# The fourth chunk's expert blocks in four iterations, and none beside the last group, in a graph layer followed by a routed expert layer

## The chip, the cores and the metric

The kernel runs on one core of one Trainium2 chip. The metric is the device time of one execution in microseconds. One core has five engines that work side by side, each through its own program in order: TensorE (PE, matrix products), VectorE (DVE), ScalarE (ACT), GpSimd (POOL) and SyncE (SP, here only the issuer of transfers). They wait for each other on semaphores. Transfers are issued by SP, ACT and POOL and carried out by 16 DMA engines.

## The reference

Input are 128 graphs of 128 nodes with 256 values each, `x`, and an adjacency `adj`, all float32.

```python
x = x + gnn(layernorm(x), adj)      # per graph: agg = eps*h + adj @ h
                                    # h = agg @ W1 + b1          (256 -> 1024)
                                    # h = silu(rmsnorm(h) * rms_weight)
                                    # out = h @ W2 + b2          (1024 -> 256)
x = x + moe(layernorm(x))           # tokens: 16384 rows of 256
# moe: logits = t @ router_w.T; the 2 largest of 8; softmax weights of these two
#      out = t + sum over the two experts e of weight_e * (gelu(t @ w1[e] + b1[e]) @ w2[e] + b2[e])
```

## The kernel before

**Groups and iterations.** Four graphs are a group; there are 32 (`NG`). Iteration `it` of every engine's `body(it)` computes the graph layer of group `it` (hidden products `hidden(j)` and output products `project(j)`, j = 0 to 7), prepares group it+1 (`nxt`: adjacency turned, aggregation, root mean square of the rows) and finishes group it-1 (`prv`: second layer norm, router logits). Each fp32 product is done as three products of a high and a low part, so ScalarE makes the high part and VectorE the low part of each operand.

**Chunks and blocks.** Groups are gathered into six chunks of 6, 6, 6, 6, 5, 3 groups (`CHUNK_GROUPS`). When a chunk's groups have their logits, the chunk is routed (`route`, `count`, `place_slots`): each token gets two rows in a list that is sorted by expert. GpSimd scatters the tokens there (`scatter`, an indirect DMA of 128 rows; a group has four tiles with two each, so eight scatters; `scatter_halves` cuts a group in two halves of four). SyncE has staged the tokens in SBUF before (`stage_rows`, a ring of three). The list is worked through in blocks of 256 rows (31, 31, 31, 31, 27, 19 blocks, 170 in all): rows loaded (`load_rows`), turned on TensorE (`turn`), first product and gelu (`block_hidden`), second product (`block_out`), stored to `ys` (`store_block`). Each block needs its expert's weights, 512 KB for each of the two products, loaded only where the expert is new (`cond=new`).

**Sums.** A unit is a tile of 128 tokens, four to a group, 128 in all. GpSimd gathers its two expert rows (`gather`, two indirect DMAs of 128 KB, into a ring of four units: the gather of unit u waits for `sum` of unit u-4), VectorE adds them to the residual (`combine(u)`, two instructions, L970 and L973), SyncE loads the residual (`load_res`) and stores the result (`store_group`).

**The planner.** `Plan` (L34 to L222) decides what stands where. From iteration 10 on, a chunk's blocks are spread over the iterations until the next chunk is ready (`run`); `avail` is the iteration in which a chunk's rows are ready: 10, 15, 21, 27, 32, 34. Iteration 32 (`NG`) has no group of its own; 32 to 36 hold the rest of the blocks. `combine`, `front`, `after` and `rest` say in which iteration a group's gathers are issued, which units are added before an iteration's blocks, which behind which block, and which behind the last block. Before: 7, 6, 6, 6, 6 blocks in iterations 27 to 31 (blocks 93 to 123), 14 in iteration 32 (124 to 137), then 8 each; one group summed in each of iterations 15 to 31; units 68 to 75 behind blocks 125 to 132, units from 76 on behind blocks from 144 on; 17 units behind block 169.

**Order on the engines.** An iteration with at least four blocks is a `burst`. In a burst, TensorE does the row scaling of the next group (`rms_rows(n)`, L1508) behind its fourth block's products; this waits for `powr`, a power that GpSimd computes (L721), which waits for `ms2`, the mean squares that VectorE takes behind the block with k = 2. GpSimd's `body` issues in this order: what is left of the last iteration's scatters, the gathers of this iteration's groups, two halves of scatters, the power, two more halves, the powers for the layer norms. The last block of an iteration gets its second product early in the next one (`late_out`).

**Held weights.** From block 132 (`HELD`) on, all experts' second weights are kept in SBUF (`room`), where the graph layer's weights were. ScalarE issues these eight loads of 512 KB (`hold(e)`, L782), one with each block of iteration 31 and one with each of the first two of iteration 32; the first waits for the last group's products.

## Time and profile before

| | us |
|---|---|
| time, median of 3 runs | 1841.36 |
| lowest and highest | 1836.25, 1846.86 |
| the profiled execution, time | 1843.46 |
| its span, first to last instruction | 1841.5 |
| TensorE busy | 1654.4 (90%) |
| VectorE busy | 1170.4 (64%) |
| ScalarE busy | 1099.9 (60%) |
| GpSimd busy | 630.8 (34%) |
| chain that ended last | PE 57%, DVE 12%, POOL 8%, issue 7%, DMA 7%, ACT 5% |
| mean granted TensorE clock | 0.957 |

A busy time is the union of an engine's instructions, not their sum. The chain is followed back from the last instruction; at each step it goes to what released it. The granted clock is a share of full speed: 1.0 is 2.4 GHz, 0.5 is 1.2 GHz, and a mean between them mixes the two. In the views in order of time, the brackets behind an instruction give how long its engine was idle before it and what ended that; an instruction without brackets followed at once.

### The profile page before, as it was taken

The page shows a single profiled execution, that of the slowest core. Times are in us where ns is not written, and L with a number is a line of the kernel's source. Part 1 is how long each engine was busy: PE and PEld are TensorE (multiplying, and loading weights), DVE is VectorE, ACT ScalarE, POOL GpSimd, SP SyncE. Part 2 cuts the span into 40 slices and gives each one's busy share as a digit, 9 for nine tenths or more (in the row PEclk, how much of TensorE's full clock was granted, in tenths as well). Part 3 has the DMA queues.
Part 4 walks back from the last instruction along what each step waited for, and adds up shares of the span by engine and source line. Part 5 has one row for each costly group of instructions (what it writes and reads, how often), then busy time and mean ns, then how long its engine had stood idle before and what let it go on. Part 6 is the DMA issues. An engine that isn't in the chain of part 4 may idle for free.

```text
span 1841.5 us, 33900 instructions
## 1 busy us (share of the span) xinstructions
PE 1654.4 (90%) x11691; PEld 1526.9 (83%) x11691; DVE 1170.4 (64%) x2599; ACT 1099.9 (60%) x1935; POOL 630.8 (34%) x627
## 2 busy tenths in 40 slices
PE   5999988988999999999999999999999998688880
PEld 4778877877999998999988899998899998678870
DVE  2665656654667756667866667775667775466573
ACT  2576556645776666776776576676676666444440
POOL 0110110362000445122266411137522237337665
PEclk8899999998999999999999999999999999899895
DMA  6164522343544547554665654556665457888995
GB/s 214 49 235 174 183 98 92 133 149 132 171 130 155 180 176 240 153 178 167 230 222 206 219 164 146 183 194 248 217 214 181 146 212 269 292 296 305 338 314 176
DMA packets 189672, 358.25 MB, mean 195 GB/s; under 512 B 20496, under 2 KB 98368, under 8 KB 189376
## 3 DMA queue, kind: packets, MB, share of 16 engines
q1 hardware_dynamic: 163536, 284.74, 46.0%
q0 software_dynamic: 24576, 67.14, 10.6%
q10 hardware_dynamic: 1392, 4.22, 0.7%
q8 instruction: 95, 1.56, 0.3%
q14 instruction: 73, 0.60, 0.1%
HBM read 329.15 MB, written 154.14 MB: 262 GB/s over the span
## 4 chain that ended last, share of the span: by engine, by line
PE 57%; DVE 12%; POOL 8%; issue 7%; DMA 7%; ACT 5%; SPq 2%; ACTq 0%; POOLq 0%; DVEq 0%
PE A L1347 7%; PE A L1349 7%; PE A L1348 7%; POOL xs L682 5%; PE F L1347 4%; PE O L1347 4%; PE F L1349 4%; PE F L1348 4%; PE O L1349 4%; PE O L1348 3%; DMA w_in<-w1d 3%; PE F L1357 3%; PE X L1504 2%; POOL late L696 2%; DMA late<-ys,slot 2%
## 5 line engine op out<-in xcount | busy, mean ns | idle before, releaser
L682 POOL DMA_INDIRECT xs<-late,slot x256 | 262.6, 1026 | 200.8 <-DMA late<-xn2d 101.3
L1347 PE MATMUL O<-room,act_hi 128*128 128x256 f32 x1024 | 303.0, 296 | 20.7 <-DVE act_lo L1175 20.7
L721 POOL TENSOR_TENSOR rrms<-ms,neg_half 128x4 f32<-128x4 f32 x32 | 36.5, 1140 | 805.1 <-DVE ms L1137 805.1
L696 POOL DMA_INDIRECT late<-ys,slot x256 | 257.9, 1007 | 126.5 <-issue 70.8
L1348 PE MATMUL O<-room,act_hi 128*128 128x256 f32 x1024 | 287.8, 281 | 0.0
L1349 PE MATMUL O<-room,act_lo 128*128 128x256 f32 x1024 | 287.7, 281 | 0.0
L1175 DVE TENSOR_TENSOR act_lo<-y,act_hi 128x512 fp32r<-128x512 f32 x256 | 176.6, 690 | 146.3 <-ACT act_hi L798 146.3
L900 ACT ACTIVATE gelu<-F,b_of 128x256 f32<-128x256 f32 x340 | 142.8, 471 | 200.8 <-PE F L1349 171.2
L792 ACT ACTIVATE y<-y,cols 128x512 f32<-128x512 f32 x256 | 183.1, 715 | 91.6 <-DVE y L1170 91.6
L1347 PE MATMUL F<-bT_hi,w_in 128*128 128x256 f32 x680 | 208.3, 306 | 32.6 <-DMA w_in<-w1d 31.0
L1170 DVE SCALAR_TENSOR_TENSOR y<-A,cols,rb 128x512 f32<-128x512 f32 x256 | 190.4, 747 | 68.2 <-PE A L1349 36.0
L1347 PE MATMUL A<-agg_hi,room 128*128 128x512 f32 x512 | 212.0, 414 | 12.1 <-DVE y L1170 12.0
L1347 PEld LDWEIGHTS O<-room,act_hi 128*128 128x128 f32 x1024 | 194.7, 190 | 31.0 <-DVE act_lo L1175 27.2
L1349 PE MATMUL A<-agg_hi,room 128*128 128x512 f32 x512 | 205.9, 402 | 0.0
L1348 PE MATMUL A<-agg_lo,room 128*128 128x512 f32 x512 | 205.7, 402 | 0.0
L956 DVE TENSOR_TENSOR late<-A,b_in 128x512 f32<-128x512 f32 x148 | 102.1, 690 | 150.9 <-PE A L1349 138.1
L1348 PEld LDWEIGHTS O<-room,act_hi 128*128 128x128 f32 x1024 | 196.1, 191 | 2.3
L1349 PE MATMUL F<-bT_hi,w_in 128*128 128x256 f32 x680 | 195.9, 288 | 0.0
L1348 PE MATMUL F<-bT_lo,w_in 128*128 128x256 f32 x680 | 195.8, 288 | 0.0
L1349 PEld LDWEIGHTS O<-room,act_lo 128*128 128x128 f32 x1024 | 194.9, 190 | 0.0
L798 ACT ACTIVATE act_hi<-y 128x512 fp32r<-128x512 f32 x256 | 161.8, 632 | 9.8 <-PE O L1349 1.6
L1347 PEld LDWEIGHTS F<-bT_hi,w_in 128*128 128x128 f32 x680 | 133.4, 196 | 37.7 <-DMA w_in<-w1d 34.1
(174 smaller groups left out, 3975.7 us busy)
## 6 DMA issues: line engine op xcount, KB each, us to landing
w_in<-w1d SPq DMA_DIRECT2D x170, 512.0 KB
w_in<-w2d SPq DMA_DIRECT2D x132, 512.0 KB
xb<-xs SPq DMA_DIRECT2D x170, 256.0 KB, 3.2
ys<-late SPq DMA_DIRECT2D x170, 256.0 KB
b_in<-b2d SPq DMA_DIRECT2D x170, 128.0 KB
x_in<-in_x_dram SPq DMA_DIRECT2D x32, 512.0 KB, 7.4
xn2d<-xn SPq DMA_DIRECT2D x32, 512.0 KB, 4.0
x2d<-x SPq DMA_DIRECT2D x32, 512.0 KB
```

The source lines that it names most:

```text
L682: pool.indirect_dma_start(xs_dram[c % 2], bass.IndirectOffsetOnAxis(ap=slot[:, c % 3, t, k:k + 1], axis=0), xst[:, g % 3, b, :], None).the ...
L696: pool.indirect_dma_start(yg[:, u % 4, k, :], None, ys_dram[c % 3], bass.IndirectOffsetOnAxis(ap=slot[:, c % 3, (g - g0) * GB + b, k:k + 1 ...
L792: act.activation(y[:, J(g, j) % NA, :], y[:, J(g, j) % NA, :], ACT.Silu, scale=rms_w_col[:, j:j + 1]).then_inc(S["silu"], 1)
L798: act.activation(act_hi[:, J(g, j) % NA, :], y[:, J(g, j) % NA, :], ACT.Copy).then_inc(S["act_hi"], 1)
L900: act.activation(gelu[:, f, :], F[1][:, f * BS:(f + 1) * BS], ACT.Gelu, bias=b1_of[:, f, plan.row_of(m):plan.row_of(m) + 1]).then_inc(S["g ...
L956: dve.tensor_tensor(yb[:, n % 2, :, :], src[:, :].rearrange("p (t d) -> p t d", t=BT), b2_in[:, n % 2, :].unsqueeze(1).broadcast_to([P, BT ...
L1170: dve.scalar_tensor_tensor(out=y[:, J(g, j) % NA, :], in0=A[j % 2][:, :], scalar=b1_col[:, j:j + 1], in1=rb[:, :], op0=ALU.add, op1=ALU.mu ...
L1175: dve.tensor_tensor(act_lo[:, J(g, j) % NA, :], y[:, J(g, j) % NA, :], act_hi[:, J(g, j) % NA, :].bitcast(F32), ALU.subtract).then_inc(S[" ...
L1347: pe.matmul(dst, hi, m_hi, start=start, stop=False, skip_group_check=True)
L1348: pe.matmul(dst, hi, m_lo, start=False, stop=False, skip_group_check=True)
L1349: return pe.matmul(dst, lo, m_hi, start=False, stop=stop, skip_group_check=True)
L1357: mm = pe.transpose(F[0][:, c * BS + t * P:c * BS + (t + 1) * P], xb[:, m % 2, t, c * P:(c + 1) * P], ident[:, :])
```

## The change

The planner gives the last iteration with a group of its own (31) no blocks (the weight in `room` is 0 there), and spreads the fourth chunk's 31 blocks over iterations 27 to 30. It lets iterations 28 and 29 sum two groups each (`two`) and sums none in iteration 31. In iteration 32 twelve units are added behind the first blocks (`TAIL_EARLY`) instead of eight, and the later ones start at block 146 (`TAIL_AGAIN`, and the new condition on `m`). In iteration 31 SyncE stages the rows before it stores the sums, and GpSimd issues all of that iteration's scatters at once, ahead of what follows. In every iteration with blocks and scatters, three halves instead of two stand ahead of GpSimd's power. The wait for a chunk's scatters moves into `load_rows`. ScalarE issues the eight held loads with blocks 124 to 127, two each.

```diff
-TAIL_EARLY = 8
-TAIL_AGAIN = 20
+TAIL_EARLY = 12
+TAIL_AGAIN = 22
@@ Plan.__init__
-                room = [1 if i < NG else FREE for i in range(it, later[0])]
-                k = -(-left * room[0] // sum(room))
+                room = [(i < NG - 1) if i < NG else FREE for i in range(it, later[0])]
+                k = -(-left * room[0] // sum(room)) if left else 0
...
-            u = list(range(GB * g, GB * g + GB))
-            self.combine[it] = self.res_first[it] = [g]
-            if it < NG:
-                self.front[it], u = u[:2], u[2:]
+            if it == NG - 1:
+                break
+            two = self.avail[-3] < it < NG - 2
+            u = list(range(GB * g, GB * (g + 1 + two)))
+            self.combine[it] = self.res_first[it] = list(range(g, g + 1 + two))
+            self.front[it], u = u[:2], u[2:]
...
-            self.store_end[it] = [g]
-            g += 1
+            self.store_end[it] = self.combine[it]
+            g += 1 + two
...
-                if u < GB * NG and n >= last_of[self.chunk_of_group[u // GB]] + GATHER_LAG:
+                if u == GB * NG:
+                    break
+                m = last_of[self.chunk_of_group[u // GB]]
+                if n >= m + GATHER_LAG or self.it_of[m] < NG - 1:
@@ SyncE
             def load_rows(n):
+                if n < plan.chunks[plan.chunk_of[n]][2] + 2:
+                    chunk_rows(n)
...
+                if it == NG - 1:
+                    for g in plan.scatter[it]:
+                        stage_rows(g)
                 if 0 <= q < NG - 1:
                     store_sums()
...
                 for n in plan.rows_first(it):
-                    chunk_rows(n)
                     load_rows(n)
...
-                if it < NG:
+                if it < NG - 1:
                     for g in plan.at(plan.scatter, it):
                         stage_rows(g)
@@ GpSimd, body
-                for g, ts in (scatter_halves(q)[4 if burst(q) else 0:] if q < NG else []):
+                for g, ts in (scatter_halves(q)[4 if burst(q) else 0:] if q < NG - 1 else []):
...
-                if it == NG:
+                if it >= NG - 1:
                     for g, ts in halves:
                         scatter(g, ts)
...
-                    for g, ts in halves[:2]:
+                    for g, ts in halves[:3]:
...
-                    for g, ts in halves[2:4]:
+                    for g, ts in halves[3:4]:
@@ ScalarE, body
-                    if it == NG - 1:
-                        hold(k)
                     if it == NG:
-                        hold(len(plan.run[NG - 1]) + k)
+                        hold(2 * k)
+                        hold(2 * k + 1)
@@ VectorE, body
-                if prv and not burst(q):
+                if prv and not burst(q) and gnn:
                     shift_sums(q)
```

## Rows read from the trace of the kernel before

**Rows 1.** Page, busy tenths in 40 slices: TensorE.

```profile
PE   5999988988999999999999999999999998688880
```

**Rows 2.** By stage: us, busy PE PEld DVE ACT POOL, clock, DMA, GB/s.

```profile
372.00:404.00 32.00, 26.43 (x153) 22.66 (x152) 15.22 (x34) 16.79 (x30) 21.41 (x21) 0.89 0.43 156
1392.00:1417.00 25.00, 24.65 (x191) 23.50 (x190) 18.33 (x38) 15.95 (x28) 9.61 (x9) 1.00 0.58 168
1467.90:1519.50 51.60, 51.19 (x384) 48.24 (x383) 37.42 (x86) 36.39 (x64) 18.80 (x19) 1.00 0.63 222
1519.50:1547.70 28.20, 26.96 (x183) 24.23 (x181) 17.41 (x38) 19.40 (x31) 21.94 (x22) 1.00 0.65 237
1547.70:1576.00 28.30, 21.69 (x162) 20.63 (x160) 14.26 (x30) 11.12 (x22) 22.00 (x23) 0.94 0.90 315
1576.00:1585.00 9.00, 0.08 (x1) 0.00 (x0) 0.69 (x1) 0.00 (x0) 0.65 (x1) 0.63 1.01 356
1585.00:1630.00 45.00, 35.03 (x247) 33.42 (x247) 22.85 (x51) 21.70 (x44) 7.70 (x8) 0.85 0.84 298
1680.00:1795.00 115.00, 93.24 (x690) 89.89 (x688) 75.74 (x141) 50.31 (x98) 73.67 (x70) 0.91 0.94 325
```

**Rows 3.** Order of time: start us, length, what; two gelus, outs 144 and 169.

```profile
1462.73 0.84 ACT L900 ACTIVATE gelu<-F,b_of 128x256 f32<-128x256 f32 x2 [0.84 <-PE F L1349]
1466.04 0.84 ACT L900 ACTIVATE gelu<-F,b_of 128x256 f32<-128x256 f32 x2 [0.84 <-PE F L1349]
...
1679.53 0.28 PE L1347 MATMUL A<-room,gelu_hi 128*128 x1
...
1793.29 0.38 PE L1347 MATMUL A<-room,gelu_hi 128*128 x1 [1.51 <-DVE gelu_lo L1273]
```

**Rows 4.** Waits of TensorE, 1630 to 1800: us in all, times, longest.

```profile
PE F L1347 <- DMA w_in<-w1d: 22.7, 10, 4.1
```

**Rows 5.** Order of time, iteration 30: GpSimd's power, VectorE's second addition, TensorE's use.

```profile
1510.45 1.05 POOL L721 TENSOR_TENSOR rrms<-ms,neg_half 128x4 f32<-128x4 f32 x1 [6.63 <-DVE ms L1137]
...
1511.38 0.48 DVE L973 SCALAR_TENSOR_TENSOR late<-late,weight 128x256 f32<-128x256 f32 x1
...
1512.06 0.28 PE L1516 MATMUL X<-ident,rrms 128*128 128x128 f32 x1
```

**Rows 6.** Waits of TensorE, 370 to 440, iterations 7 and 8.

```profile
PE X L1516 <- POOL rrms L721: 9.5, 2, 4.8
```

**Rows 7.** Order of time, GpSimd: power in iteration 25, first scatter in 30.

```profile
1241.06 1.04 POOL L721 TENSOR_TENSOR rrms<-ms,neg_half 128x4 f32<-128x4 f32 x1 [5.96 <-DVE ms L1137]
...
1493.86 1.01 POOL L682 DMA_INDIRECT xs<-late,slot  x1 [21.33 <-DMA late<-xn2d]
```

**Rows 8.** Order of time, SyncE's issues: stagings, a store, the fifth chunk's rows.

```profile
1487.28 1.71 SPq L591 DMA_DIRECT2D late<-xn2d  x3
...
1524.90 0.32 SPq L497 DMA_DIRECT2D ys<-late  x1
...
1578.62 0.87 SPq L449 DMA_DIRECT2D xb<-xs  x2
```

**Rows 9.** Order of time: last scatter of the fifth chunk, its first turn.

```profile
1564.61 0.97 POOL L682 DMA_INDIRECT xs<-late,slot  x1 [0.30 <-issue]
...
1585.10 0.48 PE L1357 MATMUL F<-ident,xb 128*128 128x128 f32 x1 [9.02 <-DMA xb<-xs]
```

**Rows 10.** Order of time, the end: gathers on GpSimd, the last sum.

```profile
1799.58 0.95 POOL L696 DMA_INDIRECT late<-ys,slot  x1 [0.30 <-DMA ys<-late]
...
1831.12 0.95 POOL L696 DMA_INDIRECT late<-ys,slot  x1 [0.30 <-issue]
...
1833.82 0.48 DVE L970 SCALAR_TENSOR_TENSOR late<-late,weight 128x256 f32<-128x256 f32 x1 [1.45 <-DMA late<-ys,slot]
```

**Rows 11.** DMA issues, 1545 to 1600: count, KB each, us to landing.

```profile
room<-w2d ACTq DMA_DIRECT2D x8, 512.0 KB, 6.1
```

**Rows 12.** Order of time, VectorE, behind the slots of the last chunk.

```profile
1644.46 0.68 DVE L956 TENSOR_TENSOR late<-A,b_in 128x512 f32<-128x512 f32 x1
```

## The prediction

> **What bounds the kernel now.** I read the utilisation slices first, then a table by stage, then TensorE's waits, then single instructions around iterations 30 to 32. In the slices TensorE stands at eight or nine tenths almost throughout; the run of eights, with a six, comes in the last seven slices [rows 1]. So two regimes: up to iteration 30 TensorE sets the pace (99% busy in iteration 30, no DMA wait), and behind it the pace is set by transfers and by what hangs on them. The table shows it: iteration 30 takes 51.6 us, the transformer part of iteration 31 28.2 us, its six expert blocks 28.3 us at a DMA share of 0.90, then 9.0 us of nothing, then 45 us at clock 0.85, and from 1680 to 1795 a DMA share of 0.94 at 325 GB/s [rows 2]; behind the last block some 46 us remain for gathers and sums.
>
> A block costs 3.31 us where nothing is late (gelu to gelu in iteration 29) [rows 3]. The six blocks of iteration 31 cost 28.3, not 19.9, and the last 25 blocks, out to out, cost 1793.29 - 1679.53 = 113.8 us, 4.55 each [rows 3]. TensorE waits 22.7 us for first weights between 1630 and 1800 [rows 4].
>
> **What the plan becomes.** Blocks per iteration from 27: 7, 6, 6, 6, 6 before; 8, 8, 8, 7, 0 after (the weight of iteration 31 is 0). Groups combined in 27 to 31: one each before; 1, 2, 2, 1, 0 after. So 18 groups are summed before iteration 32, not 17, and 13 units, not 17, are left behind the last block. All eight loads of second weights into the room go to blocks 124 to 127, two each; six of them were in iteration 31.
>
> **1. Six blocks leave iteration 31.** They leave a stretch of 28.3 us and cost 6 x 3.31 = 19.9 where they go: -8.4 us. Iteration 28's stretch of blocks has a DMA share of 0.58 [rows 2], so one more gathered unit a block, 256 KB, fits (77 GB/s beside 168). Bounds: -8.4, and -1.0 if they cost there the 4.55 of the tail.
>
> **2. A second group in iterations 28 and 29.** GpSimd issues all gathers of both groups before the power that the next group's scaling needs. The gather of a unit waits for the sum of the unit four before it. In iteration 28 the eighth unit (59) waits for unit 55, which VectorE adds behind its third block, after the mean squares and the low part of the turned rows. Iteration 30 shows VectorE in that place: a unit's second addition at 1511.38 + 0.48 = 1511.86; the power, which waits for the mean squares alone, starts at 1510.45, ends at 1511.50, and TensorE takes it at 1512.06 without a wait [rows 5]. With the ring: 1511.86 + 0.3, two gathers of 1.25, power at about 1514.6, ready for TensorE at about 1515.8. TensorE is in order and has nothing else to run: 3.7 us, twice, +7.4. That TensorE does stop for this power is seen in iterations 7 and 8, where the program has scatters ahead of it: two waits, 9.5 us together, the longer 4.8, at a granted clock of 0.89 over the first one's stretch [rows 2, 6]. Bounds: 0 (the additions come earlier than in iteration 30), and 9.5. Some half-clock time comes with it; I add 2 us, a little over half of one piece of half clock as the 0.89 over 32 us gives it (0.11 x 32 = 3.5 us lost), bounds 0 and 7.
>
> For the pauses the Trainium skill, "TensorE: Matmul & The Clock Gate", section "Why this matters for your kernels", advises against idle gaps between bursts of matmuls because the clock falls behind them. The rows of iterations 7 and 8 agree; by the rule each of the two pauses brings one fall, and by the row's 3.5 us each the sum would be 5 us higher than mine.
>
> **3. The third half of a scatter ahead of the power,** in every iteration that scatters and has blocks. Four more scatters are 4 x 1.28 = 5.1 us. GpSimd was idle before the power 6.63 us in iteration 30 and 5.96 in 25, the least of the seven iterations concerned: 0.9 us are left [rows 5, 7]. Cost 0; without that cover up to 0.9 us each in seven iterations, less TensorE's half microsecond of slack.
>
> **4. The start of the fifth chunk.** Before: SyncE comes to the row loads at 1578.62, only after block 123's out and store, though the last scatter was issued at 1564.61; rows at TensorE 1585.10, idle 9.02 us [rows 8, 9]. After, counted from iteration 30's first matmul (1467.90): power at +42.6; four scatters, the power of the sums, eight scatters of group 26 to about +60.6. Iteration 31 starts one block later than before, 51.6 + 3.3 = +54.9; late out and store at +60.7, as before 5.4 us in (the store at 1524.90 against a start of 1519.5) [rows 2, 8]; then the two stagings. A staging took 1487.28 to 1493.86 = 6.6 us with three in a row [rows 7, 8]; I take 4.5, so scatters from +65.2, sixteen x 1.28 to +85.7. Landing: no row has it alone; the last gather goes from 1831.12 to 1833.82, 2.7 us [rows 10], and for the rows, two loads in 6.4 us before beside full DMA [rows 8], with empty queues I take 3.5. TensorE starts at about +91.5. Its own work of iteration 31 ends at 54.9 + 28.2 = +83.1. Idle 8.4 against 9.0: I call it 0. The wait has changed its cause, from SyncE behind block 123 to GpSimd's scatters. Bounds: -6 (stagings and landings each at their shortest) and +6 (each as slow as in the full queues).
>
> For that landing the Trainium skill, "DMA: Bandwidth & Descriptors", section "Anatomy of one DMA — SWDGE (gpsimd) path", fits 2.0 us plus size over 436 GB/s, an estimate of 2.3 us for 128 KB, and warns that the receipt from HBM can take surprisingly long; with 2.3 the sum would be 0.4 us lower.
>
> **5. Eight held loads in four blocks.** Each is 512 KB [rows 11]: 4 MB in 4 x 3.31 = 13.2 us asks for 317 GB/s, beside rows and results of 512 KB a block, 158 GB/s, above the 356 GB/s at full share of 1576 to 1585 [rows 2]. 1 MB of it was there already; 3 MB at 356 are 8.8 us, and that stretch had 0.16 of 45 us, 7.2 us, free. Block 126's rows and biases queue behind them, and VectorE with them. The loads took with them from iteration 31 what term 1 has counted. I take +5; bounds 0 and +9.
>
> **6. Twelve units, not eight, in the first blocks.** VectorE adds one unit (1.0 us) also in blocks 133 to 136, where it computes the last chunk's slots: block 134's out starts at 1644.46 without a gap behind that work [rows 12], so for two of the four blocks the 1.0 us shows, less what the following ones give back: +1.5, bounds 0 and +4. The last unit's gather needs block 132's sum and is gone before the slots are there, so the last scatters do not move.
>
> **7. The tail.** Four units and one group less: 1 MB gathered, 0.5 read, 0.5 written, 2 MB at 325 GB/s = 6.2 us of a resource at 0.94. I take -4; bounds 0 and -6.2. Behind the last block nothing is gained: the gathers of the last chunk start when block 169's result has landed (1799.58), and the 24 of them, 1.25 us or more each, set the end; the first shows 0.30 us of idle and a result's landing as its releaser, 0.30 being the usual step between two issues [rows 10]. At most a few tenths.
>
> **8. Small parts.** Staging ahead of the stores, the wait moved into the row load, power and sums of group 31 at the start of iteration 32 (they lie in the 9 us of waiting), no sums in iteration 31's transformer part: 0.
>
> **Sum:** -8.4 + 7.4 + 2 + 0 + 5 + 1.5 - 4 = +3.5 us. The profiled execution has 1843.5 us (span 1841.5), which gives 1847; against the median of 1841.4 it is 1845.
>
> **Rivals.**
> (a) Faster: the scatters end before group 31 does and the held loads find an empty DMA. The pause of 9 us and the half clock behind it (0.15 of 45 us, 6.7 us) go, held loads cost 0: 1845 - 9 - 5 = 1831, with part of the clock 1827. It decides by whether 16 scatters and their stagings take under 20 us from iteration 31's sixth microsecond. Against: 16 x 1.28 is 20.5 alone. Chance 0.20.
> (b) Slower: the held loads starve the rows and biases of blocks 126 to 131. Full price 9 us instead of 5, one more fall of the clock (the 0.85 over 45 us, 6.7 us). 1845 + 4 + 6.7 = 1856. It decides from the point at which two held loads a block and the blocks' own transfers exceed 356 GB/s; they ask for 475. For it: with one held load a block, six blocks lost 8.4 us; against it: the first weights of both parities are there, and no new ones are wanted for some blocks. Chance 0.26.
> (c) The power is in time after all: 1845 - 9.4 = 1836, within no change. Chance 0.14.
> (d) My forecast, 1845. Chance 0.40.
>
> **Numbers.** A measurement of this kernel tells about 0.5% (9.2 us) from no change: below 1832.2 is faster, above 1850.6 slower. Faster: (a), and a tenth of (c): 0.21. Slower: (b) and a tenth of (d): 0.30. No change: 0.49. Range for 8 in 10: from 1828, (a), to 1858, (b).
>
> **What would show it.** Waits of TensorE for GpSimd's power in iterations 28 and 29 of some 3.7 us each (none in the profile before at that place): step 2. A wait for the first rows of the fifth chunk of 6 to 14 us whose chain goes back through scatters, not through SyncE: step 4. DMA near 1.0 and waits for rows or biases in the 20 us after it: step 5. First-weight waits from block 146 on under 20 us: step 7. The last 46 us unchanged: step 7. I am wrong if the pause at the fifth chunk is under 3 us, or if blocks in iterations 27 to 30 wait for weights.

## The result: 0.6% faster, and the profile after

The changed kernel takes 1830.93 us in the median (1827.67 to 1838.27), the kernel before beside it 1842.64 (1833.77 to 1848.87). The ratio is 0.9942, with a 95% interval of 0.9929 to 0.9956: 9 to 13 us less. The forecast was 1845, no change; the time lies in the range, the direction is wrong. The profiled execution of the changed kernel has a span of 1827.2 us, against 1841.5.

The page's slices of the changed kernel, TensorE, its granted clock and DMA (a digit is a tenth of the slice, 45.7 us; the line answers to [rows 1]):

```profile
PE   5999988988999999999999999999999999678880
...
PEclk8999999999999999999999999999999999789895
DMA  6264522343534556455666754567675656798994
```

The eights of the last slices are there as before, and so is the six where the fifth chunk starts; behind it there is now a seven in place of an eight, and the clock digit of that start is 7 where it was 8. The windows of the changed kernel that answer to [rows 2] (us, then busy time and instructions of PE, PEld, DVE, ACT, POOL, then clock, DMA share, GB/s): the graph layer's part of iteration 31, the pause before the fifth chunk, 45 us from its first turn, 115 us of the last blocks:

```profile
1529.36:1556.40 27.04, 26.64 (x182) 23.99 (x180) 15.29 (x33) 17.57 (x30) 16.33 (x18) 1.00 0.53 201
1556.40:1565.20 8.80, 0.09 (x1) 0.00 (x0) 3.28 (x11) 0.00 (x0) 7.05 (x8) 0.66 0.35 123
1565.20:1610.20 45.00, 28.98 (x182) 27.68 (x183) 16.41 (x36) 19.18 (x36) 13.10 (x14) 0.73 0.91 339
1668.80:1783.80 115.00, 91.53 (x692) 88.18 (x691) 72.55 (x134) 50.60 (x98) 62.91 (x60) 0.93 0.91 310
```

Iteration 31's own part takes 27.0 us (28.2 before). The pause is still 8.8 us, but with a DMA share of 0.35 where it was 1.01; the 45 us behind it have 182 matmul records where there were 247, at a clock of 0.73 instead of 0.85. That stretch got worse, so the gain must lie elsewhere. I found it with five marks that both kernels have, in the views in order of time: GpSimd's power in iteration 27, the first turn of block 124, the first matmul of block 132's second product, the last but one of block 169's, and VectorE's last addition. `after_two_halves` and `third_half` are experiments told of below: the changed kernel without the third half ahead of the power, and the kernel before with nothing but it.

| us between marks | before | changed | after_two_halves | third_half |
|---|---|---|---|---|
| start to power of iteration 27 | 1345.8 | 1326.1 | 1346.8 | 1329.0 |
| to turn of block 124 | 239.3 | 239.1 | 240.2 | 235.9 |
| to out of block 132 | 49.7 | 59.4 | 58.6 | 48.7 |
| to the end of block 169's out | 159.8 | 159.2 | 156.4 | 161.0 |
| to the last addition | 39.7 | 36.8 | 37.0 | 40.2 |

All of the gain, 19.7 us, lies before iteration 27, where the plan of the blocks and of the sums is the same in both kernels; behind it 6.0 us are lost again. (1.8 of the 19.7 us stand already at the power of iteration 12, 574.53 against 572.73, where the two kernels still do the same; third_half is 0.8 us later than before there. By about that much one execution differs from the next.) What differs before iteration 27 is one thing: the third half of the scatters ahead of the power, the edit that the prediction costed at 0.

Where those 19.7 us come from is seen in TensorE's waits between 700 and 1345 us, which hold two of the three chunks' scattering iterations (columns: engine, output tile and line, what was waited for; us in all, times, longest; O is the graph layer's output product, X its product on `agg`, A here a block's second product). Before:

```profile
PE O L1347 <- DVE act_lo L1175: 13.2, 9, 3.0
PE A L1347 <- issue: 4.3, 7, 1.3
PE X L1347 <- DVE agg_lo L1252: 3.2, 3, 1.5
```

After:

```profile
PE A L1358 <- issue: 6.3, 10, 1.3
PE O L1358 <- DVE act_lo L1186: 2.0, 2, 1.0
...
PE X L1358 <- DVE agg_lo L1263: 0.9, 3, 0.5
```

TensorE's waits for the low parts that VectorE makes fall from 16.4 to 2.9 us; those marked "issue" rise by 2.0. Iteration 26 of the kernel before shows why. GpSimd, in order of time (start, length, what; in brackets the idle time ahead of it and what ended it):

```profile
1253.92 1.00 POOL L735 TENSOR_TENSOR rstd<-var_eps,neg_half 128x4 f32<-128x4 f32 x1
1255.10 1.03 POOL L682 DMA_INDIRECT xs<-late,slot  x1 [0.19 <-issue]
...
1265.81 0.99 POOL L696 DMA_INDIRECT late<-ys,slot  x1 [0.30 <-issue]
...
1296.96 1.04 POOL L721 TENSOR_TENSOR rrms<-ms,neg_half 128x4 f32<-128x4 f32 x1 [10.56 <-DVE ms L1137]
```

VectorE and TensorE in the same iteration:

```profile
1273.07 0.48 DVE L970 SCALAR_TENSOR_TENSOR late<-late,weight 128x256 f32<-128x256 f32 x1 [1.73 <-DMA late<-ys,slot]
1277.16 0.48 DVE L970 SCALAR_TENSOR_TENSOR late<-late,weight 128x256 f32<-128x256 f32 x1 [3.09 <-DMA late<-ys,slot]
1278.14 0.68 DVE L1175 TENSOR_TENSOR act_lo<-y,act_hi 128x512 fp32r<-128x512 f32 x1
...
1278.87 0.58 PE L1347 MATMUL O<-room,act_hi 128*128 128x256 f32 x1 [2.96 <-DVE act_lo L1175]
```

The eight scatters that iteration 25 left over run from 1255.1 to 1265.8. Only behind them come this iteration's gathers. VectorE has two units to add in front of the iteration's blocks, waits for their rows (1.73 and 3.09 us), and the low part that TensorE needs stands behind these additions in VectorE's order. With the third half ahead of the power, the gathers of iteration 26 come earlier. The same power in the changed kernel and in third_half:

```profile
1281.00 1.04 POOL L733 TENSOR_TENSOR rrms<-ms,neg_half 128x4 f32<-128x4 f32 x1 [1.30 <-DVE ms L1148]
```

```profile
1254.18 1.41 POOL L696 DMA_INDIRECT late<-ys,slot  x1 [0.30 <-issue]
...
1283.87 1.04 POOL L721 TENSOR_TENSOR rrms<-ms,neg_half 128x4 f32<-128x4 f32 x1 [0.40 <-DVE ms L1137]
```

The waits are not the whole of it: behind two of the nine, that of 2.96 us and one of 1.81 us at 1311.29, TensorE's granted clock falls for a while. Behind the other seven it stays at 1.00. From the power of iteration 25 to that of 26 (columns as in [rows 2]), before and in third_half:

```profile
1241.06:1296.96 55.90, 51.37 (x356) 47.62 (x355) 35.80 (x83) 34.01 (x60) 35.78 (x35) 0.94 0.61 217
```

```profile
1234.74:1283.87 49.13, 48.71 (x351) 44.53 (x351) 35.12 (x82) 33.23 (x58) 36.32 (x35) 1.00 0.71 247
```

Of the 6.8 us, TensorE's idle time gives 4.53 - 0.42 = 4.1 and its busy time, at a clock of 1.00 for 0.94, 2.7. From the power of iteration 15 to that of 27 the changed kernel takes 598.5 us and the one before 613.6, and of these 15.0 us TensorE's idle time gives 10.5 and its busy time 4.5. The idle time of 10.56 us ahead of the power before was no spare time of the kernel. It was the lateness of TensorE and VectorE, seen from GpSimd's side.

### The profile page after: what moved, and what is told of

Read it like the earlier page. It is cut to its first block, busy times and chain, and to the rows that moved or that the text cites. A ratio compares the mean times of both kernels' runs of the same rounds, so it can differ in the third digit from the quotient of the medians.

```text
span 1827.2 us, 33902 instructions
## 1 busy us (share of the span) xinstructions
PE 1647.2 (90%) x11691; PEld 1522.3 (83%) x11691; DVE 1169.4 (64%) x2599; ACT 1100.1 (60%) x1935; POOL 624.2 (34%) x627
## 4 chain that ended last, share of the span: by engine, by line
PE 61%; DVE 12%; DMA 8%; ACT 7%; issue 6%; POOL 3%; SPq 2%; ACTq 0%; POOLq 0%; DVEq 0%
PE A L1358 8%; PE A L1359 7%; PE A L1360 7%; PE F L1358 4%; PE O L1358 4%; PE F L1360 4%; PE F L1359 4%; DMA w_in<-w1d 4%; PE O L1359 4%; PE O L1360 4%; PE F L1368 3%; PE X L1515 3%; ACT y L804 2%; ACT xn L835 2%; PE X L1474 2%
## 5 line engine op out<-in xcount | busy, mean ns | idle before, releaser
L708 POOL DMA_INDIRECT late<-ys,slot x256 | 254.2, 993 | 242.6 <-DVE late L984 162.4
L733 POOL TENSOR_TENSOR rrms<-ms,neg_half 128x4 f32<-128x4 f32 x32 | 36.8, 1150 | 684.6 <-DVE ms L1148 684.5
```

The costliest lines, as they stand in the source:

```text
L708: pool.indirect_dma_start(yg[:, u % 4, k, :], None, ys_dram[c % 3], bass.IndirectOffsetOnAxis(ap=slot[:, c % 3, (g - g0) * GB + b, k:k + 1 ...
```

## The experiments

All ratios are against the kernel before, run on the same chip, with 95% intervals.

### Which edit brings the gain: third_half, after_two_halves, four_halves

third_half and four_halves are the kernel before with

```diff
-                    for g, ts in halves[:2]:
+                    for g, ts in halves[:3]:      # four_halves: halves[:4]
...
-                    for g, ts in halves[2:4]:
+                    for g, ts in halves[3:4]:     # four_halves: halves[4:4]
```

and after_two_halves is the changed kernel with the same two lines turned back to `[:2]` and `[2:4]`.

> The kernel before, with the third half of a scatter ahead of GpSimd's power and nothing else of the change. Theory Q (the queue on GpSimd): four scatters that ran behind the power now run in GpSimd's idle time before it, so the gathers of the next iteration come 5.1 us earlier, VectorE's two front additions no longer wait for them, and TensorE no longer waits for the low part (1.0 to 3.0 us each in the profile before, near 950, 972, 1003, 1024, 1256, 1279, 1311 us). It expects 12 to 18 us less than before, the power of iteration 27 at 1326 to 1330 us against 1345.76, and the fifth chunk's pause unchanged at 9 us. Theory P (the gain lies in the plan of the last iterations): within 3 us of before.

Measured: 1820.54 us, ratio 0.9888 (0.9859 to 0.9917), 20 us less than the 1840.74 beside it, a little more than expected; the power of iteration 27 starts at 1328.98 and the pause is 8.97 us, both as expected.

> The changed kernel, with two halves ahead of the power, as before the change: all of the change but the third half. Theory Q expects it 0 to 9 us slower than the kernel before, since what is left (two power waits of 3.4 us, a wait for block 126's rows, less the six blocks taken out of iteration 31) costs 5 us net in the two profiles from iteration 27 on. Theory P expects it 8 to 12 us faster than before, as the whole change is.

Measured: 1847.22 us, ratio 1.0041 (1.0021 to 1.0061): 6.5 us slower, as theory Q said.

> The kernel before, with all four halves that an iteration scatters ahead of the power. Eight more scatters are 10.2 us; GpSimd was idle for 6.0 to 10.6 us before the power in the profile before. Theory Q expects the power late by up to 4 us in five or six of the seven iterations, TensorE waiting for it there as in iterations 7 and 8, some 3 to 4 us each, and so a time 2 to 15 us above the kernel with three halves, in all between 12 us faster and 4 us slower than before. If the power's place does not matter, it is as fast as the kernel with three halves or faster.

Measured: 1850.54 us, ratio 1.0051 (1.003 to 1.0072); TensorE waits for the power 33.0 us in nine waits, the longest 5.4. Two of these, in iterations 7 and 8, are there before as well (9.5 us, [rows 6]); the other seven, 23.4 us, are new. The direction is as expected, the price is not: 10 us above before, where at most 4 were expected.

The third half alone makes the kernel before 20 us faster; all the rest of the change without it makes it 7 us slower, and 10 us slower with it (1830.93 against 1820.54). Four halves are too many: now the power comes late, which is the wait that the prediction looked for in step 3. The best number lies between two prices that the prediction saw only one of.

### How it works: before_no_front, gathers_first, gathers_late

If VectorE's wait for the front units is the way, the kernel before must gain when no unit is added in front of the blocks.

```diff
-                self.front[it], u = u[:2], u[2:]
+                self.front[it], u = [], u
```

> The kernel before, with no unit added ahead of an iteration's blocks: all four units of the iteration's group are added behind blocks. The scatters stay where they are. Theory Q says that the loss is VectorE's wait for gathered rows inside the transformer part and the wait of TensorE behind it; it expects most of the gain of the third half here too, 8 to 18 us less than before, and the waits of TensorE for the low part in iterations 19, 20, 25 and 26 gone. Rival R: the gain of the third half comes from the scatters' own place (their transfers, or the powers behind them), so without a front addition the time stays within 3 us of before.

Measured: 1823.99 us, ratio 0.9906 (0.988 to 0.9933). Most of the gain of the third half comes back without moving a scatter. third_no_front has both edits:

> The kernel before with both the third half ahead of the power and no front additions. Theory Q says that both remove the same wait, VectorE's for late gathers in the transformer part, so they don't add up: within 5 us of the kernel with the third half alone, 1816 to 1824 us, where adding up would give 1804 us. The waits of 1.8 and 2.1 us for the low part that were left without front additions (998, 1298 us) should be gone.

Measured: 1815.94 us, ratio 0.9875 (0.9855 to 0.9896): 5 us below third_half by the medians, 2 by the ratios, whose intervals overlap, where the two edits alone bring 20 and 17. They remove the same waits: between 700 and 1345 us none for `act_lo` or `agg_lo` is left.

This still leaves open whether it is the gathers' place in the queue that counts. gathers_first is the kernel before with the gathers ahead of the left-over scatters; gathers_late is third_half with them behind the first eight scatters of the iteration.

```diff
+                early = it < NG - 1 and burst(q)      # gathers_first
+                if early:
+                    for g in plan.at(plan.combine, it):
+                        gather(g)
                 for g, ts in (scatter_halves(q)[4 if burst(q) else 0:] if q < NG else []):
                     scatter(g, ts)
-                for g in plan.at(plan.combine, it):
+                for g in (plan.at(plan.combine, it) if not early else []):
                     gather(g)
```

> The kernel before; in an iteration that follows one with blocks, GpSimd issues the gathers ahead of what is left of the last iteration's scatters, not behind it. All scatters stand on the same side of the power as before. Theory Q (the third half gains because the gathers of the next iteration come some 5 to 11 us earlier in GpSimd's queue, so that VectorE's sums, and behind them the low parts for TensorE, are no longer held up): the same gain without moving a scatter past the power, 12 to 20 us, 1822 to 1830 us; the power of iteration 26 starts 8 to 15 us earlier than 1296.96. Theory P (the gain comes from the scatters' side of the power itself, or from the next chunk's rows being in place earlier): within 4 us of before.

Measured: 1857.0 us, ratio 1.0076 (1.0053 to 1.0099). Neither theory's time. TensorE's waits, 700 to 1345 us, and the first turn of block 93 just behind:

```profile
PE F L1361 <- DMA xb<-xs: 19.7, 2, 9.9
PE O L1351 <- DVE act_lo L1179: 7.4, 6, 1.7
```

```profile
1346.36 1.12 PE L1361 MATMUL F<-ident,xb 128*128 128x128 f32 x4 [9.82 <-DMA xb<-xs]
```

The waits for act_lo fall from 13.2 to 7.4 us, and the way from the power of iteration 25 to that of 26 takes 1303.68 - 1253.64 = 50.0 us, as 49.1 in third_half, against 55.9 before: this part of theory Q holds. But the next chunk's last scatters now stand behind gathers, and in iterations 15, 21 and 27 TensorE stops for the first rows of the new chunk, 9.9, 9.8 and 9.8 us. Before has one of 0.5 us there and no other. I had not seen that those left-over scatters were only just in time. Taking the three stops out, 1857.0 - 29.5 = 1827.5, within theory Q's range; that is an estimate, not a measurement.

> third_half (1820.5 us), with the gathers of every iteration with blocks behind its first eight scatters instead of ahead of them, 10 us later in the queue in iterations that scatter. Three halves stand ahead of the power as in third_half. Theory Q: the gain of the third half is lost, 1834 to 1845 us, and the power of iteration 26 starts later than third_half's 1283.9. Theory P: the gain stays, 1817 to 1824 us.

Measured: 1931.3 us, ratio 1.0479 (1.0454 to 1.0503), more than twice as far as theory Q said. VectorE in iteration 25, then TensorE's wait:

```profile
1267.40 0.48 DVE L975 SCALAR_TENSOR_TENSOR late<-late,weight 128x256 f32<-128x256 f32 x1 [18.56 <-DMA late<-ys,slot]
```

```profile
1271.42 0.58 PE L1352 MATMUL O<-room,act_hi 128*128 128x256 f32 x1 [18.00 <-DVE act_lo L1180]
```

With three halves ahead of the power in both, only the gathers' place differs, and it costs 111 us. Theory Q had the price wrong because the scatters themselves wait for their staging, and this is iteration 25, in GpSimd's order of time:

```profile
1253.03 1.05 POOL L682 DMA_INDIRECT xs<-late,slot  x1 [30.79 <-DMA late<-xn2d]
...
1263.25 0.98 POOL L696 DMA_INDIRECT late<-ys,slot  x1 [0.30 <-issue]
```

In third_half the gathers of iteration 25 are issued from 1189.25 to 1198.50, before the scatters' wait, the first of them 3.8 us behind the power of iteration 24 (1185.49); here they stand behind that wait, and the first comes 44.0 us behind that power (1219.22): not 10 us later but 40. The wait of TensorE follows the place of the front units' gathers. Together with before_no_front this settles the mechanism: left-over scatters, then gathers, then VectorE's front additions, then the low part for TensorE. The third half wins because it takes four scatters out from between the power and the next iteration's gathers and puts them where GpSimd was idle: the gathers come earlier, and no scatter comes later.

### The second group: power_first, second_late

In the changed kernel TensorE stops twice for the power, in iterations 28 and 29:

```profile
1394.46 0.71 PE L1527 MATMUL X<-ident,rrms 128*128 128x128 f32 x4 [3.37 <-POOL rrms L733]
...
1459.11 1.16 PE L1527 MATMUL X<-ident,rrms 128*128 128x128 f32 x8 [3.37 <-POOL rrms L733]
```

power_first issues the second group's gathers behind the powers:

```diff
-                for g in plan.at(plan.combine, it):
+                groups = plan.at(plan.combine, it)
+                now = 1 if it < NG and len(groups) == 2 else len(groups)
+                for g in groups[:now]:
                     gather(g)
...
                     power_of_sums(it)
+                for g in groups[now:]:
+                    gather(g)
```

> The changed kernel, with the second group's gathers of iterations 28 and 29 issued behind GpSimd's powers instead of ahead of them. My step 2 says that each of the two waits for the power costs TensorE 3.4 us (3.37 measured in the changed kernel) and some half clock: expected 6 to 10 us under the changed kernel, 1821 to 1825 us, with both waits gone. A rival: the gathers are then late for the units behind the fourth block, VectorE waits for them and TensorE for VectorE, and the time stays within 2 us of the changed kernel.

Measured: 1833.72 us, ratio 0.9964 (0.9949 to 0.998). No gain, as the rival said. The waits for the power are gone, and near the same places TensorE stops ahead of second products instead (3.38 and 4.01 us), while VectorE waits for a gathered unit (5.18 us at 1398.92):

```profile
1401.23 0.55 PE L1362 MATMUL A<-w_in,gelu_hi 128*128 128x256 f32 x1 [3.38 <-issue]
```

second_late is power_first with a plan in which no unit stands behind the fourth block of the two iterations, so that VectorE needs the late gathers late:

```diff
+                if two:
+                    now = int(k != 2)
```

> The kernel with the second group's gathers behind the powers, in which VectorE waited 5.2 us for a gather and TensorE 3.4 and 4.0 us for VectorE in the power's place. Here, besides, no unit is added behind the fourth block and the second group's four units behind the last four blocks of iterations 28 and 29, so that the gathers have a block's time to land. Expected: neither wait, 6 to 10 us under the changed kernel (1831), 1821 to 1825 us. If it is not faster, the waits in these iterations were not on the path, which ran through something else.

Measured: 1820.77 us, ratio 0.9899 (0.9864 to 0.9933), 10 us under the changed kernel by the medians, 8 by the ratios. TensorE's waits for the power and those of power_first are both gone between 1350 and 1560. The two waits and their half clock cost about what the prediction put on them (9.4 us). The later gathers alone do not get it back; whether the new places of the units alone would, no run shows.

### The start of the fifth chunk: held_single, power_held, third_held, after_weights

From the turn of block 124 to the out of block 132 the changed kernel takes 59.4 us against 49.7. TensorE's waits there, 1565 to 1628:

```profile
PE F L1368 <- DMA xb<-xs: 14.0, 2, 8.7
PE F L1358 <- DMA w_in<-w1d: 10.3, 3, 8.8
```

held_single is the changed kernel with `hold(k)` instead of `hold(2 * k)` and `hold(2 * k + 1)`, one held load with each of the blocks 124 to 131.

> The changed kernel, with the eight held loads issued one per block with blocks 124 to 131, not two with 124 to 127. Step 5 says that two a block starve the rows and first weights (TensorE waits 5.2 us for block 126's rows and 8.8 us for a first weight in the changed kernel): expected 3 to 8 us under the changed kernel. Rival: the same 4 MB have to pass in that stretch of full DMA anyway, only later; then within 2 us of the changed kernel, the waits moved by some blocks.

Measured: 1834.93 us, ratio 0.996 (0.9942 to 0.9977), not faster than the changed kernel. The stretch takes 59.7 us, the waits only move.

power_held has this edit and that of power_first.

> Both of the last two edits on the changed kernel. If the two costs are separate, the gains add up: 9 to 18 us under the changed kernel, 1813 to 1822 us. If the plan of the last iterations is worth something of its own, it is then below the kernel that has only the third half (1820.5 us).

Measured: 1834.74 us, ratio 0.9981 (0.9966 to 0.9995): no better than either, and none of the 9 to 18 us expected.

third_held is third_half with the held loads two each with blocks 124 to 127, and the six blocks left in iteration 31.

> The kernel before with the third half ahead of the power (1820.5 us) and, beside it, only the held loads moved as in the change: two each with blocks 124 to 127, none in iteration 31. The six blocks stay in iteration 31. What is open: where the change's other parts lose their 10 us. If it is the held loads behind the fifth chunk's start (theory H), this kernel wins some 5 us in iteration 31's blocks (28.3 us for six, 20 to 23 without held loads) and loses 8 to 12 us between blocks 124 and 132 (waits for rows of some 5 us and for a first weight of over 7 us): 1823 to 1829 us. If the loss is in the plan (two groups in an iteration, twelve early units, theory G), it stays within 3 us of 1820.5 or below.

Measured: 1821.59 us, ratio 0.991 (0.988 to 0.994). From the power of iteration 27 to the turn of block 124 it takes 231.6 us, 4.4 fewer than third_half; the stretch behind takes 52.3, 3.6 more, and the time as a whole is not lower than third_half's. The time is theory G's, and the held loads' move is worth little on its own. (The turn of block 124 itself comes 8.3 us earlier in third_held's profile, but 4.0 of these stand already at the power of iteration 27, where the two kernels are the same.)

Neither the held loads' spacing nor their move alone makes the 9.8 us. SyncE's issues in the changed kernel show what else stands there:

```profile
1546.57 0.32 SPq L591 DMA_DIRECT2D x2d<-x  x1
1562.67 0.80 SPq L458 DMA_DIRECT2D xb<-xs  x2
1564.45 1.68 SPq L478 DMA_DIRECT2D w_in<-w1d  x2
...
1568.11 1.41 SPq L496 DMA_DIRECT2D b_in<-b2d  x1
1570.15 0.90 SPq L458 DMA_DIRECT2D xb<-xs  x2
```

Its wait for the scatters in this stretch, and with DMA at a share of 0.35:

```profile
SPq L457 <- DMA xs<-late,slot: 15.7, 1, 15.7
```

Behind it, it issues 2 MB of weights for blocks 124 and 125, and only then the rows of block 126, 4.9 us behind TensorE's first turn. after_weights turns this round:

```diff
+                if it != NG:
+                    for n in plan.rows_first(it):
+                        load_rows(n)
...  (the loads of the first blocks' weights and biases)
-                for n in plan.rows_first(it):
-                    load_rows(n)
+                if it == NG:
+                    for n in plan.rows_first(it):
+                        load_rows(n)
```

> The changed kernel; in iteration 32 SyncE issues the first and second weights and the biases of blocks 124 and 125 before the load of the fifth chunk's rows, which waits for the scatters, instead of behind it. Nothing is computed otherwise. Theory A (SyncE's order): the stretch from the turn of block 124 to the out of block 132, 59.4 us in the changed kernel, loses time because the weights stand behind the wait for the scatters and the rows of block 126 behind the weights, while the transfer engines were idle in iteration 31; then it falls to 51 to 53 us, the 5.2 us wait for the rows of block 126 goes, and the kernel is 6 to 8 us under the changed one, 1823 to 1825 us. Theory B (bytes): the eight held loads and the early gathers (6.5 MB more in the stretch) set its length, so the order moves only the place of the waits; the stretch stays within 2 us of 59 and the time within 2 us of the changed kernel's.

Measured: 1822.89 us, ratio 0.9902 (0.9886 to 0.9918). The stretch, and the first turns of blocks 124 and 125 with no wait for block 126 behind them:

```profile
1565.00:1617.30 52.30, 39.66 (x287) 37.84 (x287) 27.76 (x62) 25.80 (x51) 18.74 (x20) 0.85 0.94 345
```

```profile
1564.98 1.12 PE L1372 MATMUL F<-ident,xb 128*128 128x128 f32 x4 [10.06 <-DMA xb<-xs]
1567.60 1.09 PE L1372 MATMUL F<-ident,xb 128*128 128x128 f32 x4 [1.50 <-DVE bT_lo L963]
```

Theory A's stretch (52.3 us) and theory A's time; the changed kernel's wait of 5.2 us for block 126's rows is gone, a wait of 9.2 us for a first weight is still there. Of the 9.8 us lost 7.1 go away with SyncE's new order, which the new empty iteration 31 makes possible. Theory B's numbers are refuted, but not its thought. The 2 MB of weights have left the stretch for the iteration ahead of it, where DMA stood at a share of 0.37 between 1546 and the first turn and now stands at 0.76. The stretch in the changed kernel, to be held beside that of after_weights above:

```profile
1565.23:1624.65 59.42, 42.02 (x286) 40.08 (x287) 27.65 (x62) 26.26 (x51) 18.87 (x20) 0.79 0.92 344
```

The rate is the same and the bytes are fewer: 20.4 MB against 18.0. The 2.4 MB at 344 GB/s are 6.9 us, an estimate that would cover the gain by itself. third_held points the same way: it keeps the old order, moves 17.9 MB in its stretch at 342 GB/s, and takes the same 52.3 us. So the order helps because bytes leave the full stretch; what the rows of block 126 cost by standing behind the weights is not shown apart from that.

### The versions put together

second_weights is second_late with the edit of after_weights; sw_no_front has besides no front additions except in the two iterations with two groups; sw_gathers_first adds the edit of gathers_first.

> The kernel in which the second group's units stand behind the last four blocks of iterations 28 and 29, with the powers ahead of their gathers (second_late), and the same order of SyncE in iteration 32 as in after_weights. By theory A it is 5 to 7 us under second_late (1820.8), 1812 to 1816 us; by theory B within 2 us of it.

Measured: 1815.47 us, ratio 0.9858 (0.9844 to 0.9873).

> second_weights, with no unit's additions in front of an iteration's blocks except in the two iterations that have two groups. If the front additions of the other iterations still hold VectorE back with the third half in place, as third_no_front (1815.9 against 1820.5 of third_half) showed, it is 3 to 5 us under second_weights; otherwise within 2 us.

Measured: 1813.21 us, ratio 0.9848 (0.9823 to 0.9873): the best median, not separable from second_weights. Both beat the changed kernel by 15 to 18 us. Neither is clear of third_no_front (1815.94 us, 0.9855 to 0.9896), which has nothing of the change but the third half: that the new plan of the last iterations is worth anything, even with its costs mended, is not shown.

> sw_no_front (1813.2 us) with the gathers ahead of what is left of the last iteration's scatters as well. By theory Q little is left to gain where the third half already has brought the gathers forward by four scatters: 0 to 5 us less, 1808 to 1814 us. If the queue was no longer what holds VectorE, no change; if the scatters come too late for the chunk's first rows, 1 to 4 us more.

Measured: 1848.15 us, ratio 1.0037 (1.0022 to 1.0052). A clear miss, and for the reason that gathers_first had shown: the new chunks' rows are late again, with stops of 9.9, 11.3 and 11.1 us.

tnf_held is third_no_front with the held loads moved as in third_held.

> third_no_front with the eight held loads issued two each with blocks 124 to 127, as in the change, and the blocks left in iteration 31. Iteration 31 gains some 8 us by third_held's marks, and the four blocks with held loads lose it again by 4 to 8 us: 1811 to 1817 us, against 1815.9 of third_no_front.

Measured: 1818.25 us, ratio 0.9874 (0.9859 to 0.9888), no different from third_no_front, and a little above the range, which took third_held's gain in iteration 31 as 8 us where it is 4.4: once more the held loads' place gives nothing on its own.

## Why the prediction was wrong, point by point

**Step 3 failed, and it alone turns the sign.** "Cost 0, without that cover up to 0.9 us each": the step asked only whether the power would be late, and compared four more scatters with GpSimd's idle time ahead of the power. It never asked what stood behind the scatters that were moved, though what is taken out from behind the power is taken out ahead of the next iteration's gathers. It measures -20 us alone and -16 on top of the rest. The bound was written below as 0 without a reason that excluded a gain, and the rows that speak for one, VectorE's waits for late gathered units and TensorE's nine waits for low parts, were in the trace of before; the prediction's rows came from iterations 7, 8 and 28 to 36, and from 13 to 26 there was one power. "TensorE sets the pace up to iteration 30 (99% busy in iteration 30)" took one iteration for twenty.

**Without step 3 the sum was right, in part by luck.** after_two_halves is the rest of the change: +6.5 us in the median, +4.7 between the marks, against +3.5. The luck is that two misses cancel: steps 5 and 6 were put 2.4 us too low, and the 2.8 us gained behind the last block were put at nothing. Its terms, by the marks:

- Steps 1, 2 and 4 (-8.4 + 9.4 + 0 = +1.0 to the turn of block 124): 240.2 against 239.3 us from the power of iteration 27, +0.9, in after_two_halves. Step 2's mechanism is in the lines above, 3.37 us twice against 3.7. Step 4 too: the pause of the changed kernel is 8.74 us against 8.4 (10.24 in after_two_halves), its cause is now GpSimd's scatters (the last issued at 1560.21) and no longer SyncE behind block 123.
- Steps 5 and 6 (+6.5 together): +8.9 in after_two_halves, +9.8 in the changed kernel. The sign was right, the size too small. The thought, more bytes than the stretch can move, fits the rates: 342 to 349 GB/s in the changed kernel, after_two_halves, held_single, third_held and after_weights, where before has 281. What the prediction left out is SyncE's order, which holds 2 MB of weights back behind the wait for the scatters while DMA is at 0.35; 7.1 of the 9.8 us go away with it. The held loads, which it blamed, cost 3.6 us there in third_held.
- Step 7 (-4): -3.4 in after_two_halves, -0.6 in the changed kernel. The waits for first weights add up to 22.7 us between 1620 and 1790 in the changed kernel, the very sum of [rows 4]; "under 20" did not come. Why the changed kernel gains less here than after_two_halves is not settled.
- Behind the last block ("at most a few tenths"): 39.7 to 36.8 us, a gain of 2.9. Before, not 24 but 26 gathers stood there (1799.58 to 1831.12 in steps of 1.26 [rows 10]), so by the count the first two belong to the previous chunk's last unit, with which GpSimd was not through when the last result landed; in the changed kernel it waits for that result 11.66 us and then issues 24, from 1788.27. Two fewer at 1.25 us are 2.5. The count was wrong, the rule of one gather after another right.

**The rivals.** (a), the scatters end in time, did not happen: the pause stayed. (b), the held loads starve the blocks, came true in part: the stretch lost 9.8 us (steps 5 and 6 together), near its full price of 9, at a clock of 0.73 over 45 us where it was 0.85, but the held loads alone make the smaller part of it. (c) is refuted by the two waits of 3.37 us. The time of 1831 that (a) gave was reached by another way.

**The clock.** For the pauses in iterations 28 and 29 the prediction took 2 us of half clock. Behind the two waits of the changed kernel the granted clock is 0.69 over 5.54 us each time:

```profile
1394.46:1400.00 5.54, 5.54 (x34) 5.54 (x35) 0.00 (x0) 2.07 (x4) 3.90 (x4) 0.69 0.24 69
1459.11:1464.65 5.54, 5.54 (x34) 5.54 (x35) 0.00 (x0) 2.07 (x4) 3.90 (x4) 0.69 0.76 268
```

That is 0.31 x 5.54 = 1.7 us lost each, 3.4 in both. second_late, without the pauses, is 8 to 10 us faster, 6.7 of them the waits themselves, which leaves 1 to 3 us for the clock and agrees. The Trainium skill's rule against idle gaps between bursts of matmuls ("TensorE: Matmul & The Clock Gate", section "Why this matters for your kernels") would have made the term 7. The fall behind each pause that it warns of did come; what was too large is the 3.5 us a fall, which the prediction took from iterations 7 and 8.

## What to carry to other kernels

When an instruction moves ahead of another on an in-order engine, price both neighbours: what it now delays, and what no longer waits behind it at the next turn of the loop. Idle time of an engine that ends with another engine's result is not free room; ask why that result was late before you call the move free. And read at least one iteration of every kind that the edit touches: here the gain lay in the six scattering iterations before 27 and in those right behind them, and iteration 30, the one that was read closely, was the seventh.

## What the runs showed of the hardware

The prediction took 356 GB/s, at a full DMA share, as what DMA can move [rows 2]. In the stretch from the turn of block 124 the changed kernel stands at 390 to 426 GB/s in 20 of the 23 slices of 1.5 us from 1587.5 us on:

```profile
GB/s 247 314 311 314 370 386 402 348 34 51 277 300 235 104 295 407 426 410 419 399 393 389 426 401 418 404 423 421 418 421 410 399 406 361 392 421 393 366 250 165
```

And the 356 was itself a mean of unlike pieces. In slices of 0.225 us that window of the kernel before reads:

```profile
GB/s 273 319 278 382 382 328 355 405 387 350 355 355 337 300 255 187 132 214 214 423 346 414 373 355 373 401 410 382 405 414 391 410 373 437 460 396 455 391 428 410
```

A busy share of 1.01 is thus no fixed rate. 825 of the window's 1696 packets are under 2 KB; whether they make the slow slices, no run shows.

The second surprise is what a short wait of TensorE can cost beside itself. Behind the 2.96 us wait of iteration 26 a product of 256 columns takes 0.41 us for some 5 us, where it takes 0.28 again from 1287:

```profile
1279.68 0.41 PE L1347 MATMUL O<-room,act_hi 128*128 128x256 f32 x1
...
1287.31 0.28 PE L1347 MATMUL F<-bT_hi,w_in 128*128 128x256 f32 x1
```

The granted clock behind three such waits of the kernel before, of 1.90, 2.96 and 1.81 us:

```profile
972.44:976.44 4.00, 3.98 (x28) 3.64 (x29) 3.00 (x11) 1.97 (x4) 3.07 (x4) 1.00 0.29 111
1279.30:1284.20 4.90, 4.90 (x25) 4.90 (x25) 2.58 (x11) 2.96 (x4) 3.68 (x5) 0.50 0.27 107
1311.29:1316.30 5.01, 5.01 (x24) 4.44 (x24) 2.91 (x5) 2.58 (x5) 3.79 (x5) 0.66 0.90 352
```

So a wait of 2.96 us was followed by the lower level, 1.2 GHz, and one of 1.81 us too, while one of 1.90 us left the clock at 2.4 GHz: the length of the wait alone does not tell. The prediction, which took such pieces only for the pauses it knew of, did not look for them before iteration 27.
